# Moving row maxima between partition quarters: TensorE products replaced by VectorE copies

**Profiler page.** How to read it: one execution, slowest core, us unless ns; L and a number is a source line. 1 busy time by engine, 2 the same in 40 slices (tenths; PEclk the granted TensorE clock), 3 DMA queues, 4 the chain that set the end, 5 groups by cost and what they waited for, 6 DMA issues and landing times.

```text
span 356.4 us, 9952 instructions; the slowest of 8 cores (351.8 to 356.4 us)
## 1 busy us (share of the span) xinstructions
PE 323.2 (91%) x4064; PEld 273.9 (77%) x4064; DVE 259.4 (73%) x619; ACT 225.5 (63%) x664; POOL 37.6 (11%) x38
## 2 busy tenths in 40 slices
PE   1659999999999999997598869999999999999997
PEld 0537877776777778784377647888899999999996
DVE  2534888899979998789965556576248879998862
ACT  2525789887978788786553616548444977865460
POOL 1010054050213204000220001000000000000000
PEclk9966999999999999999589969999999999999999
DMA  6991392030302030005616070006037655664000
GB/s 152 313 298 50 84 342 83 4 90 3 99 4 90 2 99 5 2 2 122 247 23 217 2 243 0 0 3 210 28 120 251 189 181 209 235 237 120 0 2 29
DMA packets 21356, 39.08 MB, mean 110 GB/s; under 512 B 2752, under 2 KB 15168, under 8 KB 21184
## 3 DMA queue, kind: packets, MB, share of 16 engines
q1 hardware_dynamic: 20608, 38.19, 33.3%
q10 hardware_dynamic: 704, 0.27, 0.3%
HBM read 38.19 MB, written 0.26 MB: 108 GB/s over the span
## 4 chain that ended last, share of the span: by engine, by line
PE 82%; DVE 8%; issue 3%; DMA 3%; ACT 1%; SPq 1%; POOL 0%; DVEq 0%; ACTq 0%
PE bank L320 20%; PE bank L1332 11%; PE bank L1293 11%; PE bank L388 7%; PE bank L357 6%; PE bank L788 5%; PE bank L853 4%; DMA raw_c<-in_ctxT 3%; DVE probs L557 3%; PE bank L365 2%; PE bank L1275 2%; PE bank L815 2%; DVE PT L572 2%; PE bank L1315 2%; PE bank L370 2%
## 5 line engine op out<-in xcount | busy, mean ns | idle before, releaser
L496 ACT ACTIVATE probs<-probs,neg_max 128x416 f32<-128x416 f32 x128 | 81.0, 634 | 1.0
L557 DVE CUSTOM_DVE_ANT_0 probs<-bank,bias 128x416 f32<-128x416 f32 x128 | 67.8, 585 | 7.0 <-PE bank L357 5.8
L572 DVE STREAM_TRANSPOSE PT<-probs 128x832 f32<-128x832 f32 x64 | 66.2, 1034 | 7.5 <-PE bank L388 6.7
L1373 ACT ACTIVATE h_raw<-bank,b 128x256 f32<-128x256 f32 x56 | 25.1, 534 | 14.9 <-PE bank L1293 14.9
L357 PE MATMUL bank<-KT,QM 32*32 32x416 f32 x1024 | 33.5, 555 | 0.8 <-ACT KT L474 0.8
L1192 DVE TENSOR_TENSOR w_low<-raw_w,w_high 128x2048 fp32r<-128x2048 f32 x14 | 32.0, 2287 | 1.0 <-ACT w_high L1349 0.8
L1293 PE MATMUL bank<-allT_high,w_high 128*128 128x256 f32 x112 | 31.6, 282 | 0.0
L1332 PE MATMUL bank<-w_high,hT_high 128*128 128x256 f32 x112 | 31.5, 281 | 0.0
L1332 PE MATMUL bank<-w_high,hT_low 128*128 128x256 f32 x112 | 31.4, 281 | 0.0
L1332 PE MATMUL bank<-w_low,hT_high 128*128 128x256 f32 x112 | 31.4, 281 | 0.0
L1293 PE MATMUL bank<-allT_high,w_low 128*128 128x256 f32 x112 | 31.4, 280 | 0.0
(11 more groups left out here) (148 smaller groups left out, 756.3 us busy)
## 6 DMA issues: line engine op xcount, KB each, us to landing
raw_w<-in_w SPq DMA_DIRECT2D x16, 1024.0 KB, 7.2
bias<-in_bias SPq DMA_DIRECT2D x8, 832.0 KB, 13.8
raw_c<-in_ctxT SPq DMA_DIRECT2D x8, 417.0 KB, 5.0
raw_c<-in_ctxT SPq DMA_DIRECT2D x8, 384.0 KB, 4.9
a_wo<-in_a_wo SPq DMA_DIRECT2D x1, 2048.0 KB, 10.3
a_wq<-in_a_wq SPq DMA_DIRECT2D x1, 1536.0 KB, 12.2
b<-in_b SPq DMA_DIRECT2D x1, 1024.0 KB, 4.7
a_wk<-in_a_wk SPq DMA_DIRECT2D x1, 512.0 KB, 5.3
```

The source lines that it names most:

```text
L496: nc.scalar.activation(probs[R % 2][:, r, :], probs[R % 2][:, r, :], ACT.Exp, bias=neg_max[R % 2][:, r:r + 1], accum_out=total[:, R % TOTA ...
L557: nc.vector.tensor_tensor_reduce(probs[R % 2][:, r, :], score_bank[r][:, 0:ST * QR], bias[:, R % ROUNDS, r, :], 1.0, LOWEST, ALU.add, ALU. ...
L572: nc.vector.transpose(PT[:, slot_of(R) // 2, slot_of(R) % 2, parts, :].rearrange("p r q -> p (r q)"), probs[R % 2][:, parts, :].rearrange( ...
L1373: last = nc.scalar.activation(to[:, half, :], up_bank[q][:, half * TOK:(half + 1) * TOK], ACT.Relu, bias=b1[:, e, 2 * q + half:2 * q + hal ...
```

**Starting point.**

- median of 3 runs: 357.66 us (355.47 to 358.57)
- the profiled execution: 358.31 us, span 356.4 us on its slowest core
- spans of the 8 cores: 351.8 to 356.4 us
- busy over the span: PE 91%, PEld 77%, DVE 73%, ACT 63%, POOL 11%
- chain that ended last: PE 82%, DVE 8%, issue 3%, DMA 3%
- 60 to 80 us: of 20.00 us: PE 19.78, DVE 17.71, ACT 16.36 busy; clock 1.00
- 90 to 115 us: of 25.00 us: PE 24.78, DVE 21.99, ACT 21.05 busy; clock 1.00
- 140 to 165 us: of 25.00 us: PE 24.68, DVE 21.45, ACT 19.13 busy; clock 1.00
- 165 to 190 us: of 25.00 us: PE 18.28, DVE 20.79, ACT 14.95 busy; clock 0.80

**Reference program.**

```python
q = einsum('bld,dhk->blhk', layernorm(x), wq) + bq       # x: 32 x 64 x 256, 16 heads of 16
k = einsum('bld,dhk->blhk', ctx, wk) + bk                # ctx: 32 x 1601 x 256
v = einsum('bld,dhk->blhk', ctx, wv) + bv
logits = einsum('bqhd,bkhd->bhqk', q / 4, k) + bias      # bias: 1 x 16 x 64 x 1601
attn = softmax(logits, axis=-1)
x = x + einsum('bhqk,bkhd->bqhd', attn, v) @ wo + bo
x = x + self_attention(layernorm(x))
x = x + experts(layernorm(x))
```

**Modification.** The four partial maxima are copied by VectorE, 32 partitions at a time, to partitions 0 to 31, reduced there over the quarters, and the negated maximum is copied by VectorE to the four quarters. The first four copies and the reduction stand right after the logits, the last four copies between the two transposes. The TensorE products of both steps and ScalarE's copy are gone.

```diff
+    by_quarter = [sb(late, f"by_quarter{r}", [QR, QS_PARTS, NR]) for r in range(2)]
+    neg_row = [sb(late, f"neg_row{r}", [QR, NR]) for r in range(2)]
...
-        def turn_tops(R):
-            pe.wait_ge(s_read, NR * (R + 1))
-            if R:
-                pe.wait_ge(neg_kept, R)
-            nc.tensor.matmul(small_bank[0:NR, tops_at], top[R % 2][:, :], ident[:, :], start=True, stop=True).then_inc(tops_turned, 1)
-
-        def spread_tops(R):
-            pe.wait_ge(neg_ready, R + 1)
-            for a in range(QS_PARTS):
-                last = nc.tensor.matmul(small_bank[a * QR:(a + 1) * QR, spread_at[R % 2]], neg_row[R % 2][0:NR, :],
-                                        ident[0:NR, 0:NR], start=True, stop=True)
-            last.then_inc(neg_spread, 1)
...
             n, g = divmod(R, GROUPS)
-            turn_tops(R)
             if R + 1 < NROUND:
                 score(R + 1)
-            spread_tops(R)
...
-        def keep_spread(R):
-            act.wait_ge(neg_spread, R + 1)
-            nc.scalar.copy(neg_max[R % 2][:, :], small_bank[:, spread_at[R % 2]]).then_inc(neg_kept, 1)
-            act.wait_ge(neg_kept, R + 1)
+        def wait_largest(R):
+            act.wait_ge(neg_spread, QS_PARTS * (R + 1))
...
+        def move_tops(R):
+
+            dve.wait_ge(s_read, NR * (R + 1))
+            for a in range(QS_PARTS):
+                nc.vector.tensor_copy(by_quarter[R % 2][:, a, :], top[R % 2][a * QR:(a + 1) * QR, :]).then_inc(tops_moved, 1)
+
+        def spread_tops(R):
+            dve.wait_ge(neg_ready, R + 1)
+            if R >= 2:
+                dve.wait_ge(exp_done, NR * (R - 1))
+            for a in range(QS_PARTS):
+                nc.vector.tensor_copy(neg_max[R % 2][a * QR:(a + 1) * QR, :], neg_row[R % 2][:, :]).then_inc(neg_spread, 1)
+
         def largest(R):
-            dve.wait_ge(tops_turned, R + 1)
-            if R >= 2:
-                dve.wait_ge(neg_spread, R - 1)
-            nc.vector.tensor_reduce(neg_row[R % 2][0:NR, :], small_bank[0:NR, tops_at].rearrange("p (a q) -> p q a", a=QS_PARTS),
+            dve.wait_ge(tops_moved, QS_PARTS * (R + 1))
+            nc.vector.tensor_reduce(neg_row[R % 2][:, :], by_quarter[R % 2][:, :, :].rearrange("q a r -> q r a"),
                                     AX.X, ALU.max, negate=True).then_inc(neg_ready, 1)
...
             for r in range(NR):
                 logits(R, r)
+            move_tops(R)
+            largest(R)
             if R:
                 turn(R - 1, 0)
-            largest(R)
+            spread_tops(R)
             if R:
                 turn(R - 1, 1)
```

More of the change, by code:

```diff
@@ L180, in cross_attention @@
     top = [sb(late, f"top{r}", [P, NR]) for r in range(2)]
-    neg_row = [sb(late, f"neg_row{r}", [P, QR]) for r in range(2)]
+    by_quarter = [sb(late, f"by_quarter{r}", [QR, QS_PARTS, NR]) for r in range(2)]
+    neg_row = [sb(late, f"neg_row{r}", [QR, NR]) for r in range(2)]
     neg_max = [sb(late, f"neg_max{r}", [P, NR]) for r in range(2)]
@@ L189, in cross_attention @@
     score_bank, proj_bank, out_bank, small_bank = bank[0:4], bank[4:6], bank[6], bank[7]
-    folded_at, sums_at, tops_at = slice(P, P + NR * HD), slice(P + NR * HD, P + NR * HD + NR), slice(0, P)
-    spread_at = [slice(P + NR * r, P + NR * (r + 1)) for r in range(2)]
+    folded_at, sums_at = slice(P, P + NR * HD), slice(P + NR * HD, P + NR * HD + NR)
     heads_at = slice(BANK - P, BANK)
@@ L202, in cross_attention @@
     s_filled, s_read = sem("s_filled"), sem("s_read")
-    tops_turned, neg_ready, neg_spread, neg_kept = sem("tops_turned"), sem("neg_ready"), sem("neg_spread"), sem("neg_kept")
+    tops_moved, neg_ready, neg_spread = sem("tops_moved"), sem("neg_ready"), sem("neg_spread")
     exp_done, turned = sem("exp_done"), sem("turned")
@@ L509, in step @@
                 keep_product(n - 1)
-            keep_spread(R)
+            wait_largest(R)
             for r in range(NR // 2):
```

**Outcome.** Slower: a run takes 13.4% more time than it did.

The kernel with the change took 405.17 us (median of 4 runs, 404.4 to 406.88), the kernel before 358.12 us beside it. The ratio is 1.1337, with a 95% interval of 1.1268 to 1.1406: 47 us slower.

The account below looks back on a forecast made before the run. VectorE's order was to bound the rounds: 18 to 26 us more over 32 rounds against 16 us of removed waits, so 2 to 10 us longer, in the middle 6. Forecast 364 us, range 354 to 372.

Parts of the forecast that it names:

- VectorE comes to bound the rounds: Cross-attention rounds: TensorE full (24.78 of 25.00 us), VectorE at 21.99; the added 0.6 to 0.8 us a round falls on VectorE.
- VectorE's waits for TensorE nearly vanish, 16 us at most: Over 32 rounds, VectorE's waits for the turned maxima (9.3 us) and the product with V (6.7 us) should nearly vanish.
- a copy of 4 elements should cost 0.06 to 0.09 us: VectorE's small copies in each round: cost each, from a 64-element operation's 0.15 us hold and about 1 ns an element.
- eight of them are 0.5 to 0.7 us: VectorE's eight copies in each round: 0.5 to 0.7 us together, part of 0.6 to 0.8 us more a round.
- The layers behind keep their time: Layers after the cross-attention rounds: their time was to stay unchanged.

**Why the prediction was wrong.**

The prediction was 364 us, 354 to 372; measured were 405.17 us, ratio 1.1337. The direction was right (slower), the size was not: 47 us in place of 6.

- **VectorE comes to bound the rounds: right.** It was said that TensorE was full with VectorE close behind, and that the copies lie in VectorE's order, which then sets the time. In the kernel with the change, from 90 to 115 us VectorE is busy for 23.77 of 25 us and TensorE for 18.15, and ScalarE waits 81.9 us for the spread maxima.
- **VectorE's waits for TensorE nearly vanish, 16 us at most: right in kind, somewhat small.** The 16 us were read in a window from 38 us on, which leaves out the first rounds. VectorE's idle time before the old reduction and the transposes was 21.7 us (14.2 and 7.5) over all rounds. With the change 3.7 us were left before the transposes, 2.7 of them waits for TensorE, so 18 us were gained.
- **"a copy of 4 elements should cost 0.06 to 0.09 us": this step failed.** It cost 0.19. The estimate was the pace of neighbours that overlap (an operation of 0.22 us followed by the next after 0.15). Copies that keep their start partition do go at that pace: with all of them in partitions 0 to 31 they followed every 0.07 us and the kernel took 369.05 us. The change's copies read from partitions 0, 32, 64 and 96 in turn, or write there, and then each waits until the one before has ended (0.16 us, and 0.03 more); so does the transpose behind the last. Eight copies held VectorE for 1.49 us a round in place of 0.5 to 0.7, and the round without gaps went from 4.24 to 5.79 us. The Trainium skill has this in "VectorE: DVE Perf Modes", section "Two Vector instructions with no wait between them": an instruction starts only when all earlier VectorE instructions have finished if its input starts in another group of 32 partitions than that of the last instruction that read from this memory, or its output in another than that of the last that wrote to it. The trace agrees: 0.19 us apart across groups, 0.07 within one.
- **"eight of them are 0.5 to 0.7 us" in every round: this failed too, for want of a term for GpSimd.** During the subtractions that GpSimd makes on the next batch's context four copies took up to 4.1 us; the copies held up beside GpSimd add 19.8 us in all. With a reduction over one element in place of each copy none was held up, and the kernel took 378.6 us. The Trainium skill tells in "SBUF — State Buffer", section "Who interferes with whom", that a copy within SBUF can run in a mode that also takes the pair of ports that VectorE shares with GpSimd, under a lock held for a whole instruction, and that a reduction never does on trn2. The trace agrees in effect: the long copies end with GpSimd's instruction (116.05 and 116.02 us), and four reductions beside it keep their 0.64 us. The lock itself is not seen in the profile.
- **The layers behind keep their time: nearly.** From the last row maximum to the end it was 172.4 us before and 175.4 after. About 1.6 of these 3 us are the last round's first four copies, held up beside GpSimd (2.29 us in place of 0.73).

The main cause of the 47 us: VectorE's eight small copies a round. The sum by the profile is 1.55 us more in each of 31 full rounds (48.0), 19.8 us beside GpSimd, less about 18 us of waits that VectorE no longer has (21.7, less the 3.7 still idle before the transposes): 49.8 us, of which 1.6 lie behind the last row maximum; the 48.2 left stand against 46.4 measured in the rounds. TensorE's lower clock (0.84 over the rounds after, 0.94 before) is a consequence: with six of the eight copies left out it was 0.94 again and the kernel took 356.39 us. Nor was it TensorE that VectorE waited for: those waits came to 7.8 us in the rounds after (5.1 for scores, 2.7 for the product with V), against 26.5 before (14.0 for the turned maxima, 6.7 for the product with V, 5.8 for scores). With both losses taken away and all eight moves kept in partitions 0 to 31 it took 355.55 us, 0.9962 of the kernel before (0.9933 to 0.9991). Half by half: the copies' wait for one another was worth 36.1 us when taken away alone, the copies' delay beside GpSimd 26.6 us; both together gave 49.6 us and not the sum of 62.7. Of the difference 5.0 us are held copies (14.8 us of them with all copies in partitions 0 to 31, 19.8 with the change as it is), and some is VectorE waiting for other engines again (idle before its transposes 0.5 and 1.0 us with one loss gone, 3.6 with both); the rest stays open.

**What to carry to other kernels.**

A tiny instruction costs its pitch to the next one, and that pitch depends on what stands beside it: price a chain of small moves between groups of 32 partitions by the full duration of each (here 0.19 us, not 0.07), and count the instruction behind it too. Before a plain SBUF copy goes to VectorE in a stage where GpSimd works, look at GpSimd's row: here a 0.16 us copy lasted up to 1.90 us, and the same move made as a reduction over one element at most 0.151, which took the kernel from 405.17 to 378.6 us and leaves nothing out. Where the engine that gets the work is nearly as busy as the bound one, what is added beyond the slack counts in full.

**What the runs showed of the hardware.**

- A 32x4 copy from SBUF to SBUF lasts 0.158 us (median); two follow each other after 0.07 us with the start partition kept and after 0.19 us with it changed, whether the change is on the input or on the output side.
- A copy of 16 bytes a partition was held up to 1.90 us, the length of one GpSimd subtraction (3.91 us for two). In the group shown about two of the four were caught: its 4.08 us span the 3.91 us of two subtractions.
- A reduction over one element moves the same data at the same pace (0.146 us each, 0.18 apart across groups of 32 partitions), and none was held up beside GpSimd (at most 0.151 us).
- VectorE's transposes of 832 elements, from SBUF to SBUF, kept 1.04 us on average in the kernel after, 1.048 at most.
